# A language-model block on one core: u of the first sequence moved into the embedding stage, its weight split into its scan, its gates into the last scan

### What does this kernel compute?

```python
h = embed(ids)                                  # table row, plus a low-rank delta for 64 of the ids; 8 x 512 tokens of 1024
x = layernorm(h)
u, gate = split(x @ W_in.T, 2)                  # 2048 channels each
u = silu(causal_conv(u, 4 taps) + conv_b)
dt, B, C = split(u @ Wx.T, [64, 80]);  each rmsnorm'd
delta = softplus(dt @ Wdt.T + dt_bias)
for t in range(512):                            # 16 states a channel
    state = exp(delta[t] * A) * state + delta[t] * u[t] * B[t]
    y[t] = sum(state * C[t])
h = h + ((y + u * D) * silu(gate)) @ W_out.T
h = h + moe_ffn(layernorm(h))
```

### What does the change do?

- `embed_phase` becomes `first_phase`: between the tiles it makes 18 u tiles (16 of the first sequence, two of the second) with plain fp32 products from an unsplit copy `xf` of x, the taps, silu, the product with Wx and the norms. `p_tab` and `p_tr` have one buffer instead of two, and the loops are unrolled. Wdt of all tiles is split there in one go.
- The head of `mamba_phase` is gone. The 16 weight tiles are loaded raw in two halves each, split and stored in the steps of the first sequence.
- The gates of the first sequence and of two tiles of the second are made in the last sequence's steps.
- W_out is split wholly in `out_phase`.

```diff
-def embed_phase(nc, io, scr):
+def first_phase(nc, io, scr, dt_hl):
+    NT, NU = BATCH * TT, DT + 2
 ...
-        p_tab = [m.ps(f"p_tab{i}", [P, H]) for i in range(2)]
-        p_tr = [m.ps(f"p_tr{i}", [P, H]) for i in range(2)]
+        p_tab = m.ps("p_tab", [P, H])
+        p_tr = m.ps("p_tr", [P, H])
+        begin, last = TT, NT - 3
+        halves = [[] for _ in range(NT + 4)]
+        for n in range(2 * NU):
+            halves[begin + n * (last - begin + 1) // (2 * NU)].append((n // 2, n % 2))
 ...
+            def project(j, half):                       # TensorE
+                if not half:
+                    pe.wait_ge(wu_ld[j % 3], 16 * (j // 3 + 1))
+                    pe.wait_ge(xf_ok, TT if j < DT else 2 * TT)
+                    if j >= 2:
+                        pe.wait_ge(tap_ok, TAPS * (j - 1))
+                for k in range(KH // 2 * half, KH // 2 * (half + 1)):
+                    mm = pe.matmul(p_u[:, j % 2, :], wu[:, j % 3, P * k:P * k + P], xf[:, j // DT, k, :],
+                                   start=(k == 0), stop=(k == KH - 1))
+            for t in range(STEPS):
+                if t + 3 < NT:
+                    correct(t + 3)
+                hs = halves[t]
+                for j, half in hs[:1]:
+                    project(j, half)
+                if t + 1 < NT:
+                    turn(t + 1)
+                for j, half in hs[1:]:
+                    project(j, half)
+                for j in made_in(t - 2):
+                    if j < DT:
+                        x_product(j)
 ...
-def mamba_phase(nc, io, scr, early):
+def mamba_phase(nc, io, scr, dt_hl):
 ...
         def schedule(eng, step, between, start):
-            with eng.Fori(0, PAIRS - 1) as i:
-                for s in range(2):
-                    step(s, None, i, 0, split=True)
 ...
+            def split_on(s, ps, dt, next_dt=None):      # DMA queue of SyncE
+                q = 2 * ps + s
+                sp.wait_ge(wlo_ok, 2 * q + 2)
+                sp.dma_start(one(scr["w"], dt), w[:, s].bitcast(F32)).then_inc(w_st[s], 16)
+                if next_dt is not None:
+                    load_raw(0, next_dt)
+                    sp.wait_ge(wlo_ok, 2 * q + 3)
+                    load_raw(1, next_dt)
 ...
+                if b == 0:                              # ScalarE, ahead of exps(q, s, 4)
+                    high_w(s, ps, 1)
+                if split:                               # ScalarE, behind exps(q, s, 6)
+                    high_w(*after(s, ps), 0)
 ...
+                    if b == 0 and j == 3:               # VectorE, behind scan(q, j)
+                        low_w(s, ps, 1)
+                    if split and j == 6:
+                        low_w(*after(s, ps), 0)
 ...
-            for k in range(EARLY, DT):                  # out_phase
+            for k in range(DT):
```

### What does the profiler show before the change?

One profiled execution on the slowest core, in us unless ns is written; L12 is line 12 of the kernel. 1 busy time (PEld: TensorE's weight loads), 2 busy tenths in 40 slices (PEclk: granted clock), 3 DMA queues, 4 the chain that ended last, 5 costly groups with the idle time before them and its releaser, 6 DMA issues. The chain is left out here.

```text
span 5045.5 us, 70953 instructions
## 1 busy us (share of the span) xinstructions
PE 4588.9 (91%) x22884; PEld 3571.0 (71%) x22884; DVE 4025.2 (80%) x3208; ACT 2670.2 (53%) x4795; POOL 3209.3 (64%) x1452
## 2 busy tenths in 40 slices
PE   8798999999999999999999999985555999998999
PEld 4476777777777677777777777764444888887998
DVE  7643999999999999999999999999996333334554
ACT  1243776777677677767777767775554111111111
POOL 1002998999899899999989989999995000000000
PEclk9998999999999999999999999996677999998999
DMA  8997344543633633553363363332113545552221
GB/s 290 348 334 287 140 140 159 195 140 140 217 137 140 238 121 136 179 197 132 136 232 140 140 214 140 140 110 92 33 31 89 159 141 141 150 150 89 83 79 71
DMA packets 387237, 785.58 MB, mean 156 GB/s; under 512 B 57649, under 2 KB 207953, under 8 KB 347634
## 3 DMA queue, kind: packets, MB, share of 16 engines
q1 hardware_dynamic: 377906, 750.60, 43.0%
q0 software_dynamic: 4608, 16.78, 1.2%
q10 hardware_dynamic: 4608, 16.78, 0.8%
HBM read 564.36 MB, written 219.69 MB: 155 GB/s over the span
## 5 line engine op out<-in xcount | busy, mean ns | idle before, releaser
L697 POOL TENSOR_TENSOR ssm_db<-ssm_du,ssm_b_all 128x1024 f32<-128x1024 f32 x1024 | 2408.5, 2385 | 52.0 <-POOL ssm_du L711 19.3
L1103 DVE TENSOR_TENSOR_SCAN ssm_da<-ssm_da,ssm_db 128x1024 f32<-128x1024 f32 x768 | 1753.4, 2283 | 46.2 <-ACT ssm_da L910 32.4
L753 PE MATMUL ssm_p_in<-early 128*128 128x512 f32 x5712 | 1447.9, 406 | 49.0 <-DMA early<-xln_scratch 27.1
L910 ACT ACTIVATE ssm_da<-ssm_delta,ssm_par 128x511 f32<-128x511 f32 x2048 | 1328.1, 680 | 0.0
L753 PEld LDWEIGHTS ssm_p_in<-early 128*128 128x128 f32 x5712 | 1066.5, 190 | 323.6 <-issue 76.9
L772 PE MATMUL ssm_p_y<-ssm_ident,ssm_h 128*128 128x128 f32 x8192 | 1098.0, 287 | 202.3 <-POOL ssm_h L704 176.4
L772 PEld LDWEIGHTS ssm_p_y<-ssm_ident,ssm_h 128*128 128x128 f32 x8192 | 991.7, 149 | 370.3 <-POOL ssm_h L704 232.4
L1113 DVE TENSOR_TENSOR ssm_h<-ssm_da,ssm_c_all 128x1024 f32<-128x1024 f32 x768 | 940.4, 1225 | 61.5 <-PE ssm_p_y L772 36.0
L704 POOL TENSOR_TENSOR ssm_h<-ssm_h,ssm_c_all 128x1024 f32<-128x1024 f32 x256 | 605.6, 2366 | 177.0 <-DVE ssm_h L1103 177.0
L1103 DVE TENSOR_TENSOR_SCAN ssm_h<-ssm_da,ssm_db 128x1024 f32<-128x1024 f32 x256 | 583.2, 2278 | 2.4 <-ACT ssm_da L910 2.4
L908 ACT COPY ssm_da<-ssm_reset 128x2 f32<-128x2 f32 x1024 | 168.0, 164 | 656.2 <-DVE ssm_h L1113 509.9
(11 more groups left out here) (140 smaller groups left out, 3739.0 us busy)
## 6 DMA issues: line engine op xcount, KB each, us to landing
early<-w_scratch SPq DMA_DIRECT2D x112, 2048.0 KB, 8.1
xln_scratch<-emb_xhl SPq DMA_DIRECT2D x32, 1024.0 KB, 4.9
early<-xln_scratch SPq DMA_DIRECT2D x64, 512.0 KB, 6.9
w_scratch<-early SPq DMA_DIRECT2D x16, 2048.0 KB
u_scratch<-ssm_u_new SPq DMA_DIRECT2D x128, 256.0 KB, 3.3
g_scratch<-ssm_g_new SPq DMA_DIRECT2D x128, 256.0 KB, 3.6
ssm_u<-u_scratch SPq DMA_DIRECT2D x128, 256.0 KB, 3.0
ssm_b_all<-bc_scratch SPq DMA_DIRECT2D x64, 512.0 KB, 8.0
```

Source lines behind the costliest of these rows:

```text
L697: pool.tensor_tensor(db[:, j % DR], du[:, s:s + 1, :].to_broadcast([P, G, L]), b_all[:, G * j:G * j + G, :], ALU.mult).then_inc(db_ok, 1)
L753: mm = pe.matmul(bank[:].rearrange("p (t n) -> p t n", t=TT), w[:, s, a, at:at + P], xln[:, :, c, k, :], start=(k == 0 and n_ == 0), stop= ...
L910: a = nc.scalar.activation(da[:, j % 2, n_, 1:L], delta[:, s, 1:L], ACT.Exp, scale=par[:, s, G * j + n_:G * j + n_ + 1])
L1103: dve.tensor_tensor_scan(at.rearrange("p n l -> p (n l)"), da[:, j % 2].rearrange("p n l -> p (n l)"), db[:, j % DR].rearrange("p n l -> p ...
```

### How long did it take before?

| | |
|---|---|
| median of 3 executions | 5049.29 us |
| the profiled execution: its time, its span | 5047.32 us, 5045.5 us |
| TensorE, VectorE busy | 91%, 80% |
| ScalarE, GpSimd busy | 53%, 64% |
| mean granted TensorE clock | 0.956 |

### What happened to the run time?

The kernel now needs 0.64% less time.

The changed kernel takes 5019.27 us in the median of five executions (5011.1 to 5022.68) against 5049.29 us, a ratio of 0.9936 with a 95% interval of 0.9923 to 0.995. Its profiled execution took 5022.68 us with a span of 5020.8 us, 24.7 us less than the span before.

A forecast was written before the change was run, and what follows sets the result against it. VectorE was taken to bound the kernel in the scan, busy 467 of 480 us. From 5049 us, minus 106 for the earlier scan, plus 38 subtractions, 22 raw-half waits and 23 W_out splitting gave 5026 us; range 4980 to 5105.

The forecast's parts named there:

- The scan starts 106 us earlier: Before the scan: dropping the head of about 200 us brings the group-3 scan from 477 to 371 us, minus 106 us.
- the rival: First stage: TensorE keeps the slow rate, a tile takes 13 us, not 9, kernel near 5130 us; slower given 0.34.
- starts, single buffers and a tail: First stage: allowance beside 26 tiles 3 us longer each, within the stage's end at 335 us; no size of its own.
- The start of the scan behind it: Between first stage and scan: weights, xln, B and C load in one queue, group-3 scan 36 us on, at 371.
- the stage's length: First stage: 26 tiles 3 us longer each, with starts, single buffers and a tail, put its end at 335 us.
- 32 subtractions of 1.2 us on VectorE: Scan of the first sequence: the weight split adds these to VectorE one for one, plus 38 us.
- The raw half of the next weight tile: First sequence's steps: queued behind a 2 MB store, reaching ScalarE about when VectorE needs it; 1.5 us a step, plus 22 us.
- Eight more W_out slices split in the output stage: Output stage: it splits all 16 W_out slices itself at about 2.9 us each, eight more, plus 23 us.
- Gates made in the steps of the last sequence: Last sequence of the scan: the gates fill TensorE's idle time and cost nothing.

### Why was the prediction right in its sum and off in two of its terms?

The forecast was 5026 us, the measured time 5019 us. **The main cause** of the gain is that the head between embedding and scan is gone: from the end of the first stage to the first scan of state group 3 it took 257.5 us and takes 36.3 us now, while the u products lengthened the first stage only from 220 to 297 us, beside work of VectorE and the transfers. The scans begin 143.8 us earlier. **What eats most of it** is the weight split, which now sits in the scan of the first sequence, where VectorE sets the pace: that sequence takes 102 us longer, some 41 us by the subtractions and some 63 us by more waiting of VectorE.

- *The scan starts 106 us earlier, since 18 u products lengthen 26 embedding tiles by 3 us each and the stage ends at 335 us.* The direction and the rate were right: the table products of a tile fell from 3.78 to 1.98 us once u products ran, so the rival, by which TensorE keeps the slow rate and the kernel ends near 5130 us, is out. The size was not: the stage ended at 297 us. The 26 tiles with u products took 8.4 us each and not 9, which is about 15 of the 38 us; the rest, about 23 us, is what was put on too much for starts, single buffers and a tail. The start of the scan behind it, taken as 36 us, was right. The mis-sized term is the stage's length, and it gave 38 us too little gain. With six of eight u products left out the scan began only 24.7 us earlier, with VectorE busy for 113 of 120 us and the transfers all the time, so u hides well beside these two; TensorE was at its low rate for part of that run, which the number doesn't separate.
- *32 subtractions of 1.2 us on VectorE: plus 38 us.* They are 42 us in the changed kernel, of which 41 us lie within the first sequence. This term held only as long as VectorE waited anyway: with the raw load put ahead of the store, which takes the waits away, the 32 take 67 us. One in two then begins while GpSimd multiplies, and takes some 2.8 us and not 1.2. That the multiply is the cause is read from the traces and was not tried by itself.
- *The raw half of the next weight tile, loaded behind the 2 MB store of the split one, reaches ScalarE about when it is needed: 1.5 us a step, plus 22 us.* The mechanism is shown, the size was about a third of what it is: VectorE's idle time in the first sequence rose from 18 to 80 us. ScalarE stood 77.5 us for that half. With only the order of the two transfers turned, ScalarE's wait fell to 7 us and the kernel from 5019 to 4974 us; with only ScalarE's cast of that half and VectorE's subtraction moved behind group 7, the last state group of a step, it took 4966 us in one execution. The step missed that silu, two table loads and the exponentials stand behind the cast, 4.7 us from the end of the cast to the end of those exponentials, and that the late scan of group 7 delays the next step's group 2 too: VectorE waited 42.9 us for the exponentials of group 7 and 22.9 us for those of group 2.
- *Eight more W_out slices split in the output stage: plus 23 us.* Right: from the last scan to the first tile of the output it is 25.8 us more by the two traces, and 16 subtractions of slices run for 46.6 us where eight ran for 23.8 us; no run isolates it.
- *Gates made in the steps of the last sequence: nothing.* Nothing lost: that sequence became 6.8 us shorter, with the W_out split gone from it as well. Which of the two gave the 6.8 us was not tried.

So two terms were wrong, the stage's length by 38 us and the waits for the raw half by about 40 us, in opposite directions. That the sum came within 7 us is luck.

### What carries over to other kernels?

Work moved into a stage where one engine sets the pace costs its full length there (some 41 us of subtractions here), and a transfer that arrives late costs whatever stands behind its consumer in that engine's order; so issue the small load ahead of the big store, or put its consumer behind the urgent work (45 to 53 us here, for a few lines). Work moved into a stage costs less than its own length as long as the engine that takes it had been idle or at the low rate: 36 halves of u at 3.6 us, some 130 us, lengthened the first stage by 77 us. Price such a move by the stage's next bound and not by the moved work.

### What did the runs show of the hardware that was not expected?

The granted clock reads 1.00 from 120 to 240 us in both kernels, yet the same two table products take 3.78 us in one and 1.98 us in the other: the lengths show the 1.2 GHz level before and the 2.4 GHz level after, and the reading doesn't tell them apart there. It rose within a run of u products without a gap; in the kernel before, TensorE was busy for 90 of 120 us in that stretch, at the low level. The Trainium skill, "TensorE: Matmul & The Clock Gate", section "What's actually happening", says that the low level is the default and activity releases it; the trace agrees.

The same subtraction of 128x1024 with both inputs in SBUF takes 1.22 us when GpSimd rests (all 16 of the output stage: 1.22 to 1.23 us) and 2.5 to 2.8 us in most steps of the two reordered kernels, where it begins while GpSimd multiplies. Where the subtraction begins first, GpSimd's multiply is the longer one: 3.26 us against a median of 2.39 us, in the changed kernel:

```profile
537.90 1.20 DVE L1199 TENSOR_TENSOR ssm_w<-ssm_raw_w,ssm_w 128x1024 fp32r<-128x1024 f32 x1
```

```profile
538.06 3.26 POOL L818 TENSOR_TENSOR ssm_db<-ssm_du,ssm_b_all 128x1024 f32<-128x1024 f32 x1 [0.53 <-DVE ssm_h L1167]
```

The scans, with one input in PSUM, keep 2.28 us beside the same multiplies. The Trainium skill, "SBUF — State Buffer", section "Who interferes with whom", says that a VectorE instruction with two SBUF inputs contends with a GpSimd instruction that reads SBUF, one with at most one does not (outside VectorE's two-port modes), and that the order of issue decides who blocks; the traces agree in all three points. No run was made that takes this meeting alone away.
